# Scan of a state-space layer: another order at the end of a tile, and decay sums per channel by repeating transfers

**Profiler page.** How to read it: one execution, slowest core, us unless ns; L and a number is a source line. 1 busy time by engine, 2 the same in 40 slices (tenths; PEclk the granted TensorE clock), 3 DMA queues, 4 the chain that set the end, 5 groups by cost and what they waited for, 6 DMA issues and landing times. The chain is left out here.

```text
span 1654.0 us, 43050 instructions
## 1 busy us (share of the span) xinstructions
PE 1372.0 (83%) x11690; PEld 1096.2 (66%) x11691; DVE 1088.0 (66%) x4493; ACT 782.5 (47%) x2158; POOL 501.3 (30%) x520
## 2 busy tenths in 40 slices
PE   4758999999999999846777660599999999999797
PEld 3636777777777777733454430488888888888686
DVE  2326888888888888847888772366666666666122
ACT  3536677677667767522323210244444555455011
POOL 6200000000000000014577776344444444444000
PEclk9577999999999999968878875699999999999899
DMA  4213343343334334311332232556566566664685
GB/s 149 86 27 105 110 143 120 108 137 126 108 124 140 107 119 145 106 52 61 99 114 103 106 112 92 152 176 184 179 177 188 176 179 183 180 185 143 226 302 196
DMA packets 126309, 228.32 MB, mean 138 GB/s; under 512 B 38194, under 2 KB 83892, under 8 KB 126132
## 3 DMA queue, kind: packets, MB, share of 16 engines
q1 hardware_dynamic: 69488, 132.92, 25.5%
q0 software_dynamic: 20352, 57.37, 9.4%
q10 hardware_dynamic: 36420, 37.44, 8.5%
HBM read 102.21 MB, written 125.44 MB: 138 GB/s over the span
## 5 line engine op out<-in xcount | busy, mean ns | idle before, releaser
L1572 POOL DMA_INDIRECT y_rows<-p_y,p_to x228 | 218.7, 959 | 263.3 <-ACT p_y L1731 147.9
L1622 PE MATMUL p_y<-p_w,p_hT 88*128 x912 | 234.8, 379 | 0.0
L752 POOL TENSOR_TENSOR small<-small,c_minus_half 128x1 f32<-128x1 f32 x32 | 30.4, 950 | 624.9 <-DVE small L865 624.9
L1366 POOL DMA_INDIRECT x_rows<-row,scatter_to x192 | 188.5, 982 | 99.9 <-issue 56.5
L1705 ACT ACTIVATE p_th<-p_h 128x176 f32<-128x176 f32 x230 | 72.9, 317 | 300.4 <-DVE p_picked L1659 184.5
L1604 PE MATMUL p_h<-p_w,p_xT 128*128 x920 | 191.0, 331 | 12.7 <-issue 4.5
L701 ACT ACTIVATE xbd<-xdt 32x128 f32<-32x128 f32 x512 | 157.1, 307 | 39.4 <-DVE xdt L812 33.8
L1675 DVE SCALAR_TENSOR_TENSOR p_h<-p_th,p_h 128x176 f32<-128x176 f32 x230 | 77.6, 338 | 146.6 <-ACT p_th L1705 146.2
L1604 PEld LDWEIGHTS p_h<-p_w,p_xT 128*128 128x128 f32 x920 | 138.7, 191 | 38.6 <-issue 32.2
L1622 PEld LDWEIGHTS p_y<-p_w,p_hT 88*128 88x128 f32 x912 | 154.9, 190 | 12.4
L766 DVE SCALAR_TENSOR_TENSOR acc<-xw,c_conv_w,acc 128x128 f32<-128x128 f32 x480 | 142.8, 347 | 27.1 <-ACT acc L668 22.6
(11 more groups left out here) (250 smaller groups left out, 2802.8 us busy)
## 6 DMA issues: line engine op xcount, KB each, us to landing
x_rows<-fill SPq DMA_DIRECT2D x128, 479.5 KB, 5.1
p_xe<-x_rows ACTq DMA_DIRECT2D x234, 137.0 KB
p_y<-y_rows SPq DMA_DIRECT2D x32, 768.0 KB, 6.0
p_w<-in_w SPq DMA_DIRECT2D x128, 176.0 KB
p_x<-in_x SPq DMA_DIRECT2D x16, 512.0 KB, 4.0
xin<-in_x SPq DMA_DIRECT2D x32, 128.0 KB, 2.1
out<-p_res ACTq DMA_DIRECT2D x8, 512.0 KB, 4.7
y_rows<-p_y,p_to POOLq DMA_INDIRECT x228
```

The costliest lines, as they stand in the source:

```text
L1366: nc.gpsimd.indirect_dma_start(tok["x_rows"], bass.IndirectOffsetOnAxis(ap=tok["scatter_to"][:, r, t, k:k + 1], axis=0), tok["row"][:, r, ...
L1572: pool.indirect_dma_start(y_rows, bass.IndirectOffsetOnAxis(ap=to[:, q], axis=0), ys[:, q], None)\
L1622: last = nc.tensor.matmul(ps_y[q % 2][:, 0:H], hT[:, q % 2, k * TILE:(k + 1) * TILE], w2[:, bass.ds(buffer, 1), k * H:(k + 1) * H].rearran ...
```

**Starting point.**

| | before |
|---|---|
| time, median of 3 runs | 1654.97 us (1653.42 to 1656.89) |
| time of the profiled execution | 1656.01 us |
| its span in the trace | 1654.0 us |
| TensorE matmuls (PE) busy | 1372.0 us, 83% |
| VectorE (DVE) busy | 1088.0 us, 66% |
| ScalarE (ACT) busy | 782.5 us, 47% |
| GpSimd (POOL) busy | 501.3 us, 30% |
| moved by DMA | 228.32 MB, mean 138 GB/s |

**Reference program.**

```python
A_cum = jnp.cumsum(dA, axis=-1)                       # decay sums, per head and token of a chunk
Lmat = jnp.exp(_segsum(dA))
Y_diag = jnp.einsum('bclhn,bcshn,bhcls,bcshp->bclhp', Ccn, Bcn, Lmat, Xc)
decay_states = jnp.exp(A_cum[..., -1:] - A_cum)
states = jnp.einsum('bclhn,bhcl,bclhp->bchpn', Bcn, decay_states, Xc)
# prev_states: new = exp(A_cum[..., -1]) * carry + state, over the chunks
state_decay = jnp.exp(A_cum)
Y_off = jnp.einsum('bclhn,bchpn,bhcl->bclhp', Ccn, prev_states, state_decay)
Y = (Y_diag + Y_off).reshape(b, t, NH, P) + D[None, None, :, None] * Xh
y = Y.reshape(b, t, I) * jax.nn.silu(gate)
y = y * jax.lax.rsqrt(jnp.mean(y * y, -1, keepdims=True) + EPS) * norm_weight
out = jnp.einsum('bti,hi->bth', y, out_proj_w)
```

**Change tried.** TensorE no longer computes `token_sums`. Instead SyncE reads `cum_rows` straight into `et` with four transfers a tile, each of which reads 16 heads and repeats each of their rows 8 times; ScalarE takes the exponent in place. On TensorE the transposes of the next tile (`turn`) come before the matmuls of chunks 2 and 3, and the first part of the projection of the next tile but one comes after `carried(n, q, 1)`. On VectorE the gate is computed after the first state update, and the second state update is finished before `scale_off`. SyncE's order changes: sums, input, repeated sums, fill; the fill of a tile goes out as two transfers that read their source twice, instead of four.

```diff
-    cum_t = cum_rows.rearrange("h (n t) -> n h t", t=TILE)
+    cum_t = cum_rows.rearrange("(b h) (n t) -> n b h t", b=XB, t=TILE)
...
         def _(sp):
             def load_sums(n, q):
-                sp.dma_start(cum[:, q], cum_t[bass.ds(n, 1)].rearrange("a h t -> (a h) t")).then_inc(s[f"cum_loaded{q}"], 16)
                 for ch in range(CT):
...
-            def tile_round(n, q, ahead=True):
+            def load_token_sums(n, q):
+                sp.wait_ge(s["out_done"], done(n, 2))
+                for b in range(XB):
+                    rows = cum_t[bass.ds(n, 1), b].rearrange("a h t -> (a h) t")
+                    sp.dma_start(et[:, q, b * TILE:(b + 1) * TILE],
+                                 rows[:, None, :].to_broadcast([NH // XB, P, TILE])).then_inc(s[f"et_loaded{q}"], 16)
+
+            def tile_round(n, q, use, ahead=2):
+                if ahead > 1:
+                    sp.wait_ge(s["d3"], done(n))
+                    load_sums(n + 2, q)
                 sp.wait_ge(s["xl"], done(n, 2))
                 sp.dma_start(xin[:, q], x_tiles[:, bass.ds(n, 1), :].rearrange("p a b -> p (a b)")).then_inc(s[f"x_loaded{q}"], 16)
-                for j in range(4):
-                    sp.dma_start(blank_rows[bass.ds(4 * n + j, 1)].rearrange("a p r -> (a p) r"),
-                                 kept["fill"][0:112].rearrange("p a b -> p (a b)")).then_inc(s["filled"], 16)
-                if ahead:
-                    sp.wait_ge(s["d3"], done(n))
-                    sp.wait_ge(s["e_sum"], done(n))
-                    load_sums(n + 2, q)
+                if ahead > 0:
+                    load_token_sums(n + 1, 1 - q)
+                for j in range(2):
+                    sp.dma_start(blank_rows[bass.ds(4 * n + 2 * j, 2)].rearrange("a p r -> p a r"),
+                                 kept["fill"][0:112].rearrange("p a b -> p (a b)")[:, None, :]
+                                 .to_broadcast([112, 2, FILL // 112 * ROW])).then_inc(s["filled"], 16)
...
         def _(pe):
             def turn(n, q):
...
-                pe.wait_ge(s["e_exp"], done(n, 1))
+                pe.wait_ge(s["x_dec"], done(n, 1))
...
-            def token_sums(n, q):
-                pe.wait_ge(s["x_dec"], done(n))
-                for b in range(XB):
-                    last = nc.tensor.matmul(pd[:, b * 128:(b + 1) * 128], c["spread"][0:NH, b * 128:(b + 1) * 128],
-                                            cum[:, q], start=True, stop=True)
-                last.then_inc(s["e_sum"], 1)
...
                 if behind:
                     project_out(n - 1, 1 - q)
-                token_sums(n, q)
                 if ahead > 0:
                     decay_sums(n + 1, 1 - q, (2, 3), use + q)
                 within_chunks(n, q, (0, 1))
                 if ahead > 0:
                     project_gate(n + 1)
+                    turn(n + 1, 1 - q)
                 within_chunks(n, q, (2, 3))
-                if ahead > 0:
-                    turn(n + 1, 1 - q)
                 carried(n, q, 0)
                 chunk_states(n, q, ahead)
                 if ahead > 0:
                     c_times_b(n + 1, 1 - q)
+                carried(n, q, 1)
                 if ahead > 1:
                     project_xbc(n + 2, 0)
-                carried(n, q, 1)
...
         def _(act):
-            def token_exps(n, q):
-                act.wait_ge(s["e_sum"], done(n))
-                act.wait_ge(s["out_done"], done(n, 2))
-                nc.scalar.activation(et[:, q], pd[:], ACT.Exp).then_inc(s["e_exp"], 1)
+            def token_exps(n, q, it):
+                act.wait_ge(s[f"et_loaded{q}"], 16 * XB * it + 16 * XB + LEAD)
+                nc.scalar.activation(et[:, q], et[:, q], ACT.Exp).then_inc(s["e_exp"], 1)
...
         def _(dve):
                 if ahead:
                     scale_x(n + 1, 1 - q)
-                    silu_gate(n + 1, 1 - q)
                 decay_state(n, q, 0)
                 add_state(n, q, 0)
                 if ahead:
+                    silu_gate(n + 1, 1 - q)
                     mask_cb(n + 1, 1 - q)
                 decay_state(n, q, 1)
+                add_state(n, q, 1)
                 scale_off(n, q)
-                add_state(n, q, 1)
                 gated_y(n, q)
```

More of the change, by code:

```diff
@@ L90 @@
                 "cb_done cb_masked cum_loaded0 cum_loaded1 "
-                "d0 d1 d2 d3 e0 e1 e2 e3 m0 m1 m2 m3 x_dt x_dec spread y_diag e_sum e_exp y_off0 y_off1 "
+                "d0 d1 d2 d3 e0 e1 e2 e3 m0 m1 m2 m3 x_dt x_dec spread y_diag et_loaded0 et_loaded1 e_exp y_off0 y_off1 "
                 "s0 s1 decayed0 state0 decayed1 state1 "
@@ L104, in prepare @@
     early = ("ident", "minus_half", "ln_w", "w_dt", "dt_bias", "a_log", "later", "whole0", "whole1")
-    late = ("w_xbc", "w_gate", "conv_b", "conv_w", "until32q", "until", "spread", "ones", "w_out", "norm_w", "skip")
+    late = ("w_xbc", "w_gate", "conv_b", "conv_w", "until32q", "until", "ones", "w_out", "norm_w", "skip")
     later = [name for name in src if name not in early + late]
@@ L432, in scan @@
         by_end, by_begin = kept["by_end"], kept["by_begin"]
-        cum = sb("cum", [NH, 2, TILE])
         et = sb("et", [128, 2, CI])
@@ L472, in load_sums @@
                                  cum_s[bass.ds(n, 1), ch].rearrange("a g h l -> (a g) h l")).then_inc(s[f"cum_loaded{q}"], 16)
-            def tile_round(n, q, ahead=True):
+            def load_token_sums(n, q):
[8 more added lines that the diff above has]
+                    load_sums(n + 2, q)
                 sp.wait_ge(s["xl"], done(n, 2))
                 sp.dma_start(xin[:, q], x_tiles[:, bass.ds(n, 1), :].rearrange("p a b -> p (a b)")).then_inc(s[f"x_loaded{q}"], 16)
-                for j in range(4):
-                    sp.dma_start(blank_rows[bass.ds(4 * n + j, 1)].rearrange("a p r -> (a p) r"),
-                                 kept["fill"][0:112].rearrange("p a b -> p (a b)")).then_inc(s["filled"], 16)
-                if ahead:
-                    sp.wait_ge(s["d3"], done(n))
-                    sp.wait_ge(s["e_sum"], done(n))
-                    load_sums(n + 2, q)
+                if ahead > 0:
[4 more added lines that the diff above has]
+                                 .to_broadcast([112, 2, FILL // 112 * ROW])).then_inc(s["filled"], 16)
             load_sums(0, 0)
             load_sums(1, 1)
+            load_token_sums(0, 0)
             with sp.Fori(0, NT // 2 - 1) as it:
                 for q in range(2):
[L489 to L492, removed]
+                    tile_round(2 * it + q, q, it)
+            tile_round(NT - 2, 0, NT // 2 - 1, ahead=1)
+            tile_round(NT - 1, 1, NT // 2 - 1, ahead=0)
+            sp.wait_ge(s["filled"], 16 * 2 * NT + LEAD)
         @block.tensor
@@ L537, in decay_sums @@
             def decay_sums(n, q, chunks, use):
-                pe.wait_ge(s[f"cum_loaded{q}"], 16 * (2 * CT + 1) * use + 16 * (2 * CT + 1) + LEAD)
+                pe.wait_ge(s[f"cum_loaded{q}"], 16 * 2 * CT * use + 16 * 2 * CT + LEAD)
                 for ch in chunks:
@@ L721, in tile_round @@
                     chunk_exps(n + 1, 1 - q, (0, 1))
-                token_exps(n, q)
+                token_exps(n, q, it)
                 if ahead > 0:
@@ L1852, in build @@
         scan_only = ("w_xbc", "w_gate", "w_dt", "conv_w", "conv_b", "until", "until32q", "later", "whole0", "whole1",
-                     "spread", "by_end", "by_begin")
+                     "by_end", "by_begin")
         c = {name: sb("c_" + name, list(ap.shape)) for name, ap in src.items() if name not in scan_only}
@@ L1907, in constants @@
     k["by_end"] = np.broadcast_to(end[:, None, None, :], (128, 2, 2, HG * CH))
-    k["spread"] = (np.arange(CI)[None, :] // P) == p
     k["until32q"] = 0.25 * ((p % CH) <= l[:, :CH])
```

**Outcome.** Change in run time: -1.5%.

The changed kernel took 1629.97 us (median of 3 runs, 1628.47 to 1632.21) against 1654.97 us before: 25.0 us less, a ratio of 0.985 with a 95% interval of 0.9825 to 0.9874. The span of the profiled execution fell from 1654.0 to 1630.2 us.

A forecast was written before the change was run, and what follows sets the result against it. The scan was taken as the bound, a 17.88 us loop through VectorE and ScalarE. 0.7 us times 31 rounds is 22 us, less one for ties on TensorE, giving 1634 us, 1624 to 1647 in 8 of 10 cases.

The forecast's parts named there:

- the wait for x: VectorE's idle time in the scan until TensorE has transposed x, 0.69 and 0.81 us; removing it saves about 0.7 us a round.
- The path: Scan loop: xdt on VectorE, ScalarE's 5.08 us of copies, newest taps, VectorE's older taps, then the wait for x.
- ties on TensorE: One us taken off the 22 us gain, for TensorE staying within some tenths of the loop.
- the new place of the transposes: On TensorE, transposes no longer follow the matmuls of chunks 2 and 3; with the sums gone, about 0.7 us a round.
- the shorter wait for bank_off: VectorE's reordered work shortens its 1.08 us wait, state updated before the gate; not added to the sum.
- y would be finished about 1 us sooner: On VectorE, from the shorter wait for bank_off; not added, since VectorE would then meet taps timed by ScalarE's copies.
- TensorE's load: TensorE loses 1.04 us of work a round, from 57.07 of 60 us busy, and should stop being nearly full.
- The feared way to a slower kernel: Layer input queued behind fill and sums lands late, holding ScalarE 1 us a round: 0.3 us net, 1664 us; slower 0.08.

**Why the prediction was right.**

The main cause is that the four matmuls that spread the decay sums no longer stand ahead of the transposes of the next tile on TensorE. Before, VectorE waited 0.75 us in every round of the scan for the transposed x (19.6 us in 26 rounds); after, not at all. That wait lay on the loop that sets the round, so the steady round fell from 17.90 to 17.07 us, and the kernel went from 1654.97 to 1629.97 us. Two runs show it together. With the decay sums read by transfers and every order on TensorE and VectorE left as before, the kernel took 1630.66 us, the whole gain; with four matmuls of the same shape added to that kernel at the old place, their result unused, it took 1657.65 us again, and the wait for x was back at 17.8 us in 26 rounds.

**The loop.** A round on VectorE begins with xdt, its first product with the transposed x. The prediction said that the round goes from xdt through ScalarE's 5.08 us of copies to the newest taps, and from there through VectorE's work to the wait for x, and that only that wait could be taken out of it. The wait was the right one. The path was not quite the one that closed the loop: before, ScalarE had the newest taps that VectorE needs ready at 410.73, and VectorE began the older taps at 410.89, 0.61 us after the start of its product with the gate, as soon as its own work let it. So ScalarE's side was a near tie, with about 0.13 us to spare: counted from xdt VectorE began at 7.62 us, and in the kernel in which it did have to wait for ScalarE, at 7.49 us. What made x late was a path through TensorE. These are rows of the kernel before:

```profile
409.80 1.13 PE L547 MATMUL ring<-c_by_end,c_by_begin 52*128 52x512 f32 x4 [0.77 <-DVE state L843]
410.27 0.46 ACT L668 ACTIVATE acc<-bank_xbc,c_conv_b,c_conv_w 128x128 f32<-128x128 f32 x1
410.28 0.69 DVE L860 SCALAR_TENSOR_TENSOR y<-y,gate 128x512 f32<-128x512 f32 x1
411.10 1.99 PE L609 MATMUL bank_out<-c_w_out,y 128*128 128x256 f32 x8 [0.18 <-DVE y L860]
```

TensorE waited 0.77 us for VectorE's second addition to the state (19.9 us in 26 rounds), and from there to the end of the transposes at 421.00 its longest wait was 0.18 us; the 1.04 us of sums stood in that stretch. The loop thus ran from xdt through VectorE's state updates, its 1.08 us wait for the carried state's product (bank_off) among them, to TensorE's sums and transposes and back to xdt: 6.53 us from xdt to 409.80 and 11.35 us from there to the next xdt, 17.88 in all. With the sums out of it VectorE's own work and the waits left in it set the round, with ScalarE's copies close behind. With the transposes put back to their old place in the changed kernel, VectorE was done 0.2 us before the newest taps, and leaving two of ScalarE's 16 copies out of that kernel cut the round from 17.08 to 16.76 us.

**The size.** The prediction expected 0.7 us a round, 22 us, less one for ties on TensorE: 21 us. The runs gave 0.83 us in a steady round and 25.0 us. The term was taken from the smaller of the two waits in view (0.69 and 0.81 us) where the mean over 26 rounds was 0.75; the rest, some 0.08 us a round, lies in small gaps, half of it between xdt and the older taps (7.62 to 7.58 us). The one us for ties was not needed: the new wait of 0.30 us a round for TensorE's chunk states came where the wait for bank_off had become shorter.

**What took the wait away.** The prediction named two steps together, the matmuls of the sums and the new place of the transposes. The runs part them in one direction. The new place brought nothing beside the removed matmuls: without it the changed kernel took 1629.73 us, and with it TensorE waits 0.23 us for their source, cv from VectorE, in every second round. But the two do not add: with the sums still multiplied, TensorE's and VectorE's new orders together brought the kernel to 1640.25 us, where TensorE with its additional work came late with the products behind the transposes. That the new place of the transposes did this is not shown: in that kernel VectorE's second addition to the state also comes sooner, and TensorE's 0.77 us wait for it is gone.

**VectorE's order.** The prediction left the shorter wait for bank_off out of the sum, and rightly: with VectorE's old order put back in the changed kernel that wait was 1.1 us a round again, and the time was 1631.22 us. The reason it gave, that VectorE would then meet ScalarE's taps, holds to within 0.13 us. But one step of it was wrong: it said that y would be finished about 1 us sooner. Counted from xdt, the product with the gate began after 7.01 us before (403.27 to 410.28) and after 6.97 us in the changed kernel (408.20 to 415.17):

```profile
415.17 0.69 DVE L858 SCALAR_TENSOR_TENSOR y<-y,gate 128x512 f32<-128x512 f32 x1
```

The wait fell only from 1.08 to 0.49 us, and a new one of 0.29 us for the chunk states came. The rest went behind it: with the addition to the state now directly after the product that it needs, 2.77 us pass from that product to the one with the gate (412.40 to 415.17), where 2.52 us passed before (407.76 to 410.28). Nothing hung on that step, since the sum did not use it.

**TensorE's load.** That TensorE was 95% busy by its matmuls was not by itself the limit; where the sums stood was. The new orders alone gained 14.8 us with all of its work in place, and the two copies left out on ScalarE shortened the round by another 0.32 us with none of TensorE's work removed. The Trainium skill, "Perfetto Trace Analysis", section "Identifying the Most-Contended Engine", says that matmul busy time is not a good measure of how close a kernel is to roofline, as pipelined instructions look smaller in the trace. The trace agrees that the share is a poor guide: it was 57.07 of 60 us before and 57.18 after, and tells nothing of the work that was taken away or of the 5% by which the rounds became shorter.

**The feared way to a slower kernel.** The layer's input, which now stands behind the fill and the loads of the sums in SyncE's queue, could have come late. It did not: the scaling on ScalarE at 414.03 uses the input whose transfer was issued at 396.56, 17.5 us earlier, and such a transfer lands in 2.1 us. The fill itself, whose 3.29 us of issue the prediction carried over, took 0.98 us as two transfers.

**What to carry to other kernels.**

In a steady loop over several engines, add up each engine's waits over many rounds and follow the path that closes the loop, on every engine that it passes. Here VectorE had two waits for TensorE. Both stood on the loop, yet taking 1.04 us of matmuls out of TensorE's part of it removed the shorter one (0.75 us) and was the whole gain. The longer one (1.08 us) could then stay in full, since another path, through ScalarE's copies, was only 0.13 us shorter: a near tie hides what a wait is worth, so look for the next path before pricing one. A small product that stands ahead of another engine's input in an in-order queue can delay that engine in every round (here 1.04 us of matmuls cost 0.74 us: rounds of 17.88 against 17.14 us), so it is worth feeding it in another way before reordering anything. The transfers that did it here were issued from 401.69 to 404.48 and used by ScalarE's exponent at 418.50, 14 us after the last, and it did not wait.

**What the runs showed of the hardware.**

- The repeating transfers read the DRAM once for every repeat: HBM reads rose from 102.21 to 109.29 MB, which is the 128 transfers of 64 KiB (8.39 MB) less the 32 loads of the sums (1.05 MB) and the constant (0.26 MB) that went away. One landed in 3.0 us although only 8 KiB of its source is distinct.
- A fill of twice the size landed in 7.3 instead of 5.1 us, so 1.9 MB takes less time to issue (0.98 us for two against 3.29 us for four) but each transfer is longer under way. The small loads issued behind it took longer to issue: from 186 to 646 us, `c_by_end` took 0.33 to 0.44 us before and up to 1.51 us in the changed kernel (at 391.78). The waits listed for TensorE, which uses them, name none of them.

```profile
x_rows<-fill SPq DMA_DIRECT2D x64, 959.0 KB, 7.3
...
et<-cum_rows SPq DMA_DIRECT2D x128, 64.0 KB, 3.0
```

- ScalarE's exponent over 128x512 took 0.60 us out of the bank of TensorE and 0.71 us in place in `et`, in SBUF. The Trainium skill, "Perfetto Trace Analysis", section "Optimizing Scalar/DVE Operations", gives ScalarE a larger fixed cost on SBUF than on PSUM (about 93 against 51 ns, and about twice as much in profiled latency); the 0.11 us measured here go the same way.
- Why rounds of 16.97 and 17.16 us alternate in the changed kernel, where they were even before, was not settled. The difference stands between VectorE's mean square and its next product with the mask, 0.23 us apart in one round (404.48 to 404.71) and 0.07 us in the next (421.63 to 421.70). The rounds are even again, at 17.08 us, with the transposes put back.
